# Gathering rows two slots sooner, copying the sums inside the experts' block, and fetching three w1 matrices between the products

## What was changed

Three things are changed. GpSimd issues the gather of slot q + 6, not q + 4, after the add of slot q, with the same four buffers. The two copies of the sums to the output are issued by SyncE and ScalarE within the experts' block, and the separate block is gone. Three of the w1 matrices (experts 0, 1 and 2) are fetched at blocks 41, 41 and 45 of the products into two staging buffers, converted by ScalarE at blocks 42, 43 and 46 and split by VectorE at 43, 44 and 47; the other thirteen follow the products, with the lists of staging buffers and of splits moved to match.

```diff
--- before.py
+++ after.py
@@ -57,16 +57,16 @@
             (0, 6, "both"), (0, 7, "both"), (1, 4, "both"), (1, 5, "both"), (1, 0, "both"), (1, 1, "both"),
             (1, 6, "both"), (1, 7, "both"), (1, 3, "both"), (1, 2, "both")]
 
-STAGED = [4, 5, 0, 1, 2, 3, 4, 5, 0, 1, 2, 3, 4, 5, 0, 1]
-
-BETWEEN = []
+STAGED = [0, 1, 2, 3, 4, 5, 0, 1, 2, 3, 4, 5, 0]
+
+BETWEEN = [(41, 42, 43), (41, 43, 44), (45, 46, 47)]
 RAWS = 2
 TOGETHER = 8
 
 LEAVES = (42, 45, 48, 50, 53, 56, 60)
 ROUTES = [(7, 6), (5, 4), (1,), (0,), (3,), (2,)]
 BY_POOL = ()
-AFTER = ((0, 1, 2, 3), (4, 5), (6, 7, 8, 9, 10, 11, 12, 13, 14, 15))
+AFTER = ((3, 4, 5), (6, 7), (8, 9, 10, 11, 12, 13, 14, 15))
 STAGES = 6
 
 NOTES = 3
@@ -624,7 +624,7 @@
             older = stage_of(n)[1]
             if older >= 0:
                 let_go(sp, older)
-            elif STAGED[n] >= STAGES - 2:
+            elif STAGED[n - len(BETWEEN)] >= STAGES - 2:
                 sp.wait_ge(deg_made, max(plan.columns_by))
             elif STAGED[n - len(BETWEEN)] % 2 == 0:
                 free(plan.holders[kept + STAGED[n - len(BETWEEN)] // 2])
@@ -705,8 +705,6 @@
                 row_roots(b)
             if kind == "note":
                 send_notes(*b)
-            if kind == "low":
-                low_part(b)
         for route in routes[-2:]:
             send_notes(route, 0)
         for q in range(NOTES):
@@ -1122,6 +1120,8 @@
                 choose(b)
             if kind == "order":
                 order(b)
+            if kind == "low":
+                low_part(b)
         evict_pair(0)
         evict_pair(1)
         left, right = units[-2:]
@@ -1332,7 +1332,7 @@
             self.of(1)
 
 
-def experts(nc, ctx, b1a, b2a, rows, sums, consts, at, ids, dst, gates, tile_expert, due, weights):
+def experts(nc, ctx, b1a, b2a, rows, sums, consts, at, ids, dst, gates, tile_expert, due, weights, out):
     def sb(name, shape, dt=F32):
         return ctx.enter_context(nc.sbuf_tensor(name, shape, dt))
 
@@ -1344,6 +1344,8 @@
 
     UNROLL = 16
     RG = 4
+
+    AHEAD = 2
     xg = sb("xg", [P, RG, C])
     xgr = sb("xgr", [P, C], F32R)
     xgl = sb("xgl", [P, C], F32R)
@@ -1362,6 +1364,7 @@
 
     xg_loaded = [sem(f"xg_loaded{i}") for i in range(RG)]
     added = [sem(f"added{i}") for i in range(2)]
+    out_stored = sem("out_stored")
     xg_turned = sem("xg_turned")
     xg_high = sem("xg_high")
     xg_low = sem("xg_low")
@@ -1396,6 +1399,16 @@
         for q in range(first, SLOTS + 1):
             stage(q, q % 4, known.around(q, q))
 
+    def all_added(eng):
+        eng.wait_ge(added[0], 16 * ((SLOTS + 1) // 2))
+        eng.wait_ge(added[1], 16 * (SLOTS // 2))
+
+    @block.sync
+    def _(sp):
+        all_added(sp)
+        sp.dma_start(out[0:N // 2, :], sums[0:N // 2, :]).then_inc(out_stored, 16)
+        sp.wait_ge(out_stored, 16 * 2)
+
     @block.gpsimd
     def _(pool):
         def gather(q):
@@ -1418,14 +1431,13 @@
             pool.indirect_dma_start(sums, bass.IndirectOffsetOnAxis(ap=dst[:, q:q + 1].bitcast(U32), axis=0),
                                     yo[:, q % 2, :], None, compute_op=ALU.add).then_inc(added[q % 2], 16)
 
-        for q in range(RG):
+        for q in range(RG + AHEAD):
             gather(q)
         for q in range(SLOTS):
             add(q)
-            if q + RG < SLOTS:
-                gather(q + RG)
-        pool.wait_ge(added[0], 16 * ((SLOTS + 1) // 2))
-        pool.wait_ge(added[1], 16 * (SLOTS // 2))
+            if q + RG + AHEAD < SLOTS:
+                gather(q + RG + AHEAD)
+        all_added(pool)
 
     @block.scalar
     def _(act):
@@ -1449,6 +1461,8 @@
                                ).then_inc(yo_ready, 1)
 
         stages(act, stage)
+        all_added(act)
+        act.dma_start(out[N // 2:N, :], sums[N // 2:N, :]).then_inc(out_stored, 16)
 
     @block.vector
     def _(dve):
@@ -1536,25 +1550,6 @@
         stages(pe, stage)
 
 
-def deliver(nc, ctx, sums, out):
-
-    PARTS = 2
-    out_stored = ctx.enter_context(nc.semaphore("out_stored"))
-    block = ctx.enter_context(nc.Block())
-
-    def part(ap, k):
-        return ap[k * N // PARTS:(k + 1) * N // PARTS, :]
-
-    @block.sync
-    def _(sp):
-        sp.dma_start(part(out, 0), part(sums, 0)).then_inc(out_stored, 16)
-        sp.wait_ge(out_stored, 16 * PARTS)
-
-    @block.scalar
-    def _(act):
-        act.dma_start(part(out, 1), part(sums, 1)).then_inc(out_stored, 16)
-
-
 def graph_then_experts(nc, x, adj, adj_rows, w, gate_w, gate_b, w1, b1, w2, b2, const, out):
     at, width = const_slices()
     rows = nc.dram_tensor("rows", [N, C], F32, kind="Internal").ap()
@@ -1591,9 +1586,7 @@
             graph_layer(nc, ctx, x, adj, adj_rows, w, gate_w, gate_b, b1, b2, const, rows, notes, sums, consts, at, acc,
                         ids, dst, gates, tile_expert, due, raw, weights, spare, b1a, b2a)
         with ExitStack() as ctx:
-            experts(nc, ctx, b1a, b2a, rows, sums, consts, at, ids, dst, gates, tile_expert, due, weights)
-        with ExitStack() as ctx:
-            deliver(nc, ctx, sums, out)
+            experts(nc, ctx, b1a, b2a, rows, sums, consts, at, ids, dst, gates, tile_expert, due, weights, out)
 
 
 # ---- launch: one core; inputs and outputs as the reference has them ----
```

## What the kernel has to compute

```python
def _L0_gnn_ref(x, adj, w):
    A = adj + jnp.eye(adj.shape[0], dtype=adj.dtype)
    deg = jnp.sum(A, axis=1)
    d_inv_sqrt = jax.lax.rsqrt(deg)
    A_hat = A * d_inv_sqrt[:, None] * d_inv_sqrt[None, :]
    return jax.nn.elu((A_hat @ x) @ w)
...
    logits = jnp.einsum('bsh,he->bse', x, gate_w) + gate_b
    topk_vals, topk_idx = jax.lax.top_k(logits, K)       # K = 2 of E = 8
    topk_weights = jax.nn.softmax(topk_vals, axis=-1)
    ...
    h = jax.nn.relu(jnp.einsum('bsh,ehf->bsef', x, w1) + b1)      # 256 -> 512
    expert_out = jnp.einsum('bsef,efh->bseh', h, w2) + b2         # 512 -> 256
    return jnp.einsum('bseh,bse->bsh', expert_out, weights)
...
x = x + _L0_gnn_ref(_layernorm(x), adj, L0_gnn_w)
x = x + _L0_ffn_ref(_layernorm(x)[None], ...)[0]
```

## The kernel as it stood

| what | value |
|---|---|
| median of 3 runs | 880.82 us (879.66 to 884.19) |
| the profiled execution's own time | 884.87 us |
| its span | 883.0 us |
| PE / PEld busy | 725.7 / 677.5 us (82% / 77%) |
| DVE busy | 520.6 us (59%) |
| ACT busy | 391.4 us (44%) |
| POOL busy | 313.8 us (36%) |
| PE in 640 to 860 us | 184.51 us of 220.00 |
| POOL in 640 to 860 us | 136.53 us of 220.00 |
| xg gather, issue to landing | 2.8 us median |
| add to sums, issue to landing | 3.8 us median |
| out copies, issue to landing | 14.5 and 15.6 us |

### Profiler output for the unedited kernel

How to read it: one execution, slowest core, us unless ns; L and a number is a source line. 1 busy time by engine, 2 the same in 40 slices (tenths; PEclk the granted TensorE clock), 3 DMA queues, 4 the chain that set the end, 5 groups by cost and what they waited for, 6 DMA issues and landing times. The chain is left out here.

```text
span 883.0 us, 16213 instructions
## 1 busy us (share of the span) xinstructions
PE 725.7 (82%) x5436; PEld 677.5 (77%) x5437; DVE 520.6 (59%) x1045; ACT 391.4 (44%) x549; POOL 313.8 (36%) x418
## 2 busy tenths in 40 slices
PE   5879789999999999999996205888888888888860
PEld 4879789999999999999996204777677677767650
DVE  3665775777767657686767742555555555555430
ACT  4666665546446455666455330333233333333220
POOL 3000000000000012236877731666666666666640
PEclk9789999999999999999999556999999999999995
DMA  9968878766767763778996892343333333334325
GB/s 338 408 278 345 319 305 314 289 219 248 284 220 273 257 243 140 273 251 238 159 197 146 149 255 89 53 66 57 63 63 59 59 60 59 60 60 65 60 37 195
DMA packets 55992, 160.12 MB, mean 181 GB/s; under 512 B 7361, under 2 KB 37185, under 8 KB 43329
## 3 DMA queue, kind: packets, MB, share of 16 engines
q1 hardware_dynamic: 38896, 136.89, 46.5%
q0 software_dynamic: 15904, 19.35, 13.8%
q10 hardware_dynamic: 1136, 3.15, 1.4%
HBM read 141.20 MB, written 22.35 MB: 185 GB/s over the span
## 5 line engine op out<-in xcount | busy, mean ns | idle before, releaser
L1187 PE MATMUL ps_prod<-w1r,w2r 128*128 128x256 f32 x1664 | 308.7, 286 | 11.5 <-DVE w2r L919 7.8
L1187 PEld LDWEIGHTS ps_prod<-w1r,w2r 128*128 128x128 f32 x1664 | 264.0, 194 | 12.2 <-DVE w2r L919 8.3
L1187 PE MATMUL ps_prod<-w1l,w2r 128*128 128x256 f32 x832 | 237.0, 285 | 0.0
L919 DVE TENSOR_TENSOR w2r<-raw,w2r 128x2048 fp32r<-128x2048 f32 x55 | 126.1, 2292 | 82.7 <-ACT w2r L742 82.5
L1187 PEld LDWEIGHTS ps_prod<-w1l,w2r 128*128 128x128 f32 x832 | 161.3, 194 | 0.0
L742 ACT ACTIVATE w2r<-raw 128x2048 fp32r<-128x2048 f32 x55 | 105.1, 1911 | 126.5 <-PE ps_prod L1187 100.4
L1418 POOL DMA_INDIRECT sums<-yo,dst x71 | 112.7, 1588 | 94.2 <-ACT yo L1448 92.0
L696 POOL MEMSET eb<- 128x256 f32 x1 | 0.3, 311 | 296.7 <-DVE w1l L944 296.7
L1443 ACT ACTIVATE hr<-ps_ht 128x512 fp32r<-128x512 f32 x71 | 42.5, 598 | 112.9 <-PE ps_ht L1533 112.9
L1525 PE MATMUL ps_o<-w2r,hr 128*128 x284 | 85.8, 302 | 3.9 <-issue 2.4
L672 POOL DMA_INDIRECT notes<-note,place x64 | 79.6, 1243 | 25.2 <-issue 18.9
(11 more groups left out here) (183 smaller groups left out, 1366.8 us busy)
## 6 DMA issues: line engine op xcount, KB each, us to landing
raw<-adj_in SPq DMA_DIRECT2D x55, 1024.0 KB, 6.9
raw<-adj_rows_in SPq DMA_DIRECT2D x18, 1024.0 KB, 8.2
spare_l<-adj_rows_in SPq DMA_DIRECT2D x9, 1024.0 KB, 7.9
spare_r<-adj_rows_in SPq DMA_DIRECT2D x8, 1024.0 KB, 8.1
spare_r<-adj_in SPq DMA_DIRECT2D x5, 1024.0 KB, 6.0
ring_end<-w_in SPq DMA_DIRECT2D x10, 512.0 KB, 17.8
acc<-x_in SPq DMA_DIRECT2D x8, 512.0 KB, 12.4
spare_l<-adj_in SPq DMA_DIRECT2D x4, 1024.0 KB, 7.1
```

Of the source, the lines that this page charges most:

```text
L919: dve.tensor_tensor(al[:, b.n % 2, :, :], ring(b.slot), ar[:, b.n % 2, :, :].bitcast(F32), ALU.subtract).then_inc(a_low, 1)
L1187: last = pe.matmul(halves[b.group.half][:, i, :], lhs, rhs, start=(b.first and sub == 0 and i % 2 == 0 and q == 0), stop=(b.closes and sub ...
```

## Forecast, written ahead of the run

It took TensorE, waiting for late gathered rows in the experts' slots, as the bound. Slots 50, end 2 and early matrices 3 us off 880.8 gave 826 us, range 815 to 842.

## On the chip

The edit saved 6.2% of the run time.

The changed kernel takes 828.05 us (median of 4 runs, 826.7 to 828.79) against 882.51 us for the kernel before; the ratio is 0.9384, with a 95% interval of 0.935 to 0.9417. The profiled execution took 827.79 us, its span is 825.8 us.

What follows compares the result with a forecast made beforehand.

Steps and rivals of the forecast that it cites:

- term for the slots: Experts' stage: slots go from 4.39 to 3.60 us, 55 us at most over 70, of which 50 us taken.
- term for the end: End of the experts' block: copying the sums inside it drops one barrier between last add's landing and copies, about 2 us.
- two slots more of lead: Experts' gathers: issuing them two slots sooner, about 7 us, exceeds the longest gather wait of 2.7 us; the buffers allow it.
- GpSimd as the next bound: Experts' slots: GpSimd's own work takes 180 us for about 59 slots, 3.1 us each, under TensorE's 3.60.
- The feared way to slower: Denser indirect DMAs of GpSimd make adds set over 4.4 us a slot, early splits stall products: 888 us; slower 0.03.
- What stays of the waits: Experts' slots: waits at eight experts' boundaries, the loop's back edges and last slots stay, so 50 of 55 us.
- The three early matrices: Stretch after the products: 1.5 MB and three splits leave it, where GpSimd waits 9.02 us for notes; net 3 us gained.
- The feared costs: ScalarE's first four conversions depend on late loads ahead of the last row norms; VectorE and ScalarE get three more pieces between products.

## Afterwards

### Why the prediction was right, and where its terms were off

The main cause: gathers were issued too late. With the gathers alone issued two slots sooner the kernel took 833.95 us instead of 881.45, and TensorE's waits for gathered rows fell from 68.9 us in 58 waits to a single one of 5.2 us at the start. The forecast was 826 us, in a range of 815 to 842; 828.05 was measured. Alone, the three parts gave 47.5, 3.1 and 4.6 us, together 55.2; the whole gave 54.5 against the four runs taken beside it (882.51 - 828.05) and 53.4 against the 14 of the experiments (881.45), so they add up to within 2 us. That the forecast came within 2 us is in part luck: its term for the slots was 2.5 us too large and its term for the end 2.6 us too small.

- **What bounds the slots.** The forecast said that TensorE was paced by rows arriving late, in a loop: the gather of slot q + 4 was issued behind the add of slot q, which waits for that slot's result. This held. Between 560 and 800 us TensorE was busy 205.53 of 240.00 us before and 237.32 after. The gather takes 2.8 us to land before and after, so its latency was not shortened, only covered. The forecast named two slots more of lead as more than enough. With only one slot more the whole change took 826.6 us, and no wait was left either but the first: apart from that one, the longest wait before was 2.7 us, under one slot of 3.60. It also held that four buffers suffice: GpSimd waited for a free one once, for 2.1 us.

- **The latency that has to be covered.** The trace shows 2.8 us (median) from a gather's issue to its landing. The Trainium skill, DMA: Bandwidth & Descriptors, section "Anatomy of one DMA — SWDGE (gpsimd) path", puts a DMA issued from GpSimd at about 2.0 us plus its bytes over 436e3 per us; an estimate by that page for the 128 KB of a slot is 2.3 us. The measurement is somewhat longer, and it decides.

- **GpSimd as the next bound.** The forecast put its own work at 3.1 us a slot from its idle time, under the 3.60 us of TensorE. It held: after the change GpSimd still waits 39.2 us for results between 550 and 800 us, and slots follow each other in 3.60 us. The feared way to slower, that denser indirect DMAs hold each other up, did not come: gathers land in 2.8 us and adds in 3.8 us (medians) before and after.

- **What stays of the waits: 5 us were allowed, of a possible 55, giving 50.** The gathers gave 47.5, so this term was 2.5 us too large. The forecast had named back edges of the loop, last slots and experts' boundaries, and gave no working for the 5 us. After the change the stretch from the first output sum to the last add is 806.38 - 546.80 = 259.6 us, or 7.6 over 70 x 3.60 = 252, so 7.6 us stay and not 5. Of these, 5.4 us are the five slots in which the 16-slot loop is entered, repeated or left, 0.6 to 1.3 us each. Some 2.1 us more are the way from the last output sum (804.30) to the last add, which took as long before (2.16 us); the slot length of 4.39 us, 307.4 over 70, had included it as if it could go. The forecast expected the start of each expert's slots to hold the chain up too. It does not: GpSimd waits 6.8 us there for earlier adds, seven times, and no step of TensorE lengthens, as only five of the 70 distances between slots are over 3.66 us, and those are the edges of the loop.

- **The end.** The forecast took 2 us for leaving out one end of a block, without a row for it; 4.6 us were measured with the copies moved alone. The step that was mis-sized is this one: from the last add to the copies' issue it takes 8.4 to 8.6 us with a block between and 3.70 without, so the change of block costs 4.7 to 4.9 us beyond the landing of the add. The trace of the kernel before already held this term: 8.38 us from the last add to the copies, of which the landing of an add is 3.8, leave 4.6.

- **The three early matrices.** 3 us net were forecast, and 3.1 were measured with them alone (ratio 0.9964, 0.994 to 0.9988). The size was right, though no working was given for it and the times leave 1.1 to 5.3 us open; the place was missed. The forecast looked at the wait for the notes to land, 9.02 us. It is shorter in these profiles (7.42 us with the whole change, 7.66 with the matrices alone), but GpSimd came to it later: from the last sum of the products to the issue of the reading it takes 49.1 us on average in the three profiles with the early matrices and 48.7 in the three without, so nothing was gained there. All of it came one step later, from that issue to the first gather: 8.2 us on average against 12.1. The reading itself took 2.9 to 3.1 us with the early matrices and 5.1, 7.2 and 8.4 without, where the DMA engines were 0.30, 0.63 and 0.90 busy from 526 to 534 us, because the last bias transfer was issued 6 to 15 us later there. The feared costs did not come: the last row norms started at 486.81 us instead of 487.86, and from 312 to 440 us, where the early conversions (330.60 to 353.52 us) and splits (338.09 to 361.79 us) fall, TensorE was busy all the 128 us, before and after.

### What to carry to other kernels

Where a transfer is issued behind something that depends on the result of a recent step, count the steps between its issue and its use, and compare the spare time with the longest wait: one step of 3.60 us covered waits of up to 2.7 us, and a deeper lead was worth nothing. A steady pace read from two undisturbed steps of the same profile forecasts the gain well, if the loop's edges and the last step are set apart. The price of ending a block can be read ahead of the change: the time from the last transfer to the first instruction behind the block, less the landing of that transfer (here 8.38 - 3.8 = 4.6 us, as was then measured). A small transfer that gates the next stage is worth idle DMA engines: look at what large loads are in flight when it is issued.

### What the runs showed of the hardware that was not expected

- Ending one block and starting the next cost 4.7 to 5.0 us on the path here (8.38, 8.51 and 8.57 us from the last add to the copies' issue, against 3.52 to 3.72 within one block).
- Where the loop of 16 slots repeats, TensorE's slot takes 4.87 to 4.89 us instead of 3.60, and its weight loads stand idle for their own issue (0.57 and 0.71 us in the instance shown). The Trainium skill, Runtime: NRT & Kernel Launch, section "Instruction fetch mechanics", says that a taken branch to a target outside the fetched window stalls until the page has been fetched. The trace agrees in the place, but the slots where the loop is entered and left are longer too (4.63 and 4.16 us), and no run here separates the fetch from the other work at the branch.
- A 256 KB read of notes took 8.4 us while the DMA engines were 0.90 busy, 7.2 us at 0.63, 5.1 us at 0.30, and 2.9 to 3.1 us when they were nearly idle (0.05 to 0.12). The shares are those of 526 to 534 us.
